# A three-layer feature-crossing network on eight cores: layer 1 factors loaded whole, fewer units shuffled, and new orders on every engine

### Which function is being tuned?

```python
def _L0_rec_ref(embeddings, W0, W1, W2):
    x0 = embeddings                                   # (512, 32, 16): 32 rows gathered from 32 tables for each sample
    xk = x0
    outs = []
    for W in (W0, W1, W2):                            # W0 (32, 32, 64), W1 and W2 (32, 64, 64)
        xk = jax.nn.relu(jnp.einsum('bmd,bhd,mhk->bkd', x0, xk, W))
        outs.append(jnp.sum(xk, axis=2))
    return jnp.concatenate(outs, axis=1)
...
h = jnp.concatenate([z, dense_ctx], axis=1)           # (512, 208)
h = jnp.maximum(h @ W_top1 + b_top1, 0.0)             # 512 wide
h = jnp.maximum(h @ W_top2 + b_top2, 0.0)             # 256 wide
y = h @ W_top3
```

### What does the change do?

- `left1` of B and C is loaded whole, with all four shifts (512 KB each), as that of D was; before, one shift was loaded (128 KB) and VectorE made the other three with six shuffles in all.
- Seven units of `x_bc` are shuffled in place of nine, so nine are loaded in place of seven; a unit is loaded by one DMA in place of two, and `x_rep` by two in place of four.
- The product of layer 1 of chunk D goes from GpSimd to VectorE. VectorE has 22 large products in place of 23, GpSimd 13 in place of 12.
- `w2` is loaded right after `w1`. `left1` of D is loaded behind all units of `x_bc`; before, four units were loaded after it.
- Three warm-up products stand on TensorE behind the arrival of `x_rep` of B, in place of none.
- All lists of products, contractions, evacuations and sums are in a new order; (1, C), (2, A) and (2, D) are kept in SBUF in place of (1, B) and (1, D).

```diff
 DVE_PRODUCTS = FIRST_TILES + [
-    unit(2, A_, 3), unit(2, A_, 1), unit(2, C_, 0), unit(2, A_, 2), unit(2, C_, 1), unit(2, B_, 3), unit(2, C_, 3),
-    unit(2, C_, 2), unit(3, A_, 1), unit(3, A_, 0), unit(2, D_, 3), unit(3, A_, 3), unit(3, A_, 2), unit(2, D_, 1),
-    unit(3, C_, 0), unit(3, C_, 1), unit(3, C_, 3), unit(3, B_, 3), unit(3, C_, 2), unit(3, D_, 0), unit(3, D_, 1),
-    unit(3, D_, 2), unit(3, D_, 3)]
+    unit(2, A_, 1), unit(2, A_, 3), unit(2, B_, 2), unit(2, C_, 3), unit(2, B_, 3), unit(1, D_, 0), unit(2, B_, 1),
+    unit(2, B_, 0), unit(2, C_, 1), unit(2, D_, 2), unit(2, D_, 3), unit(2, D_, 0), unit(2, D_, 1), unit(3, B_, 2),
+    unit(3, C_, 3), unit(3, B_, 1), unit(3, C_, 1), unit(3, C_, 0), unit(3, B_, 3), unit(3, C_, 2), unit(3, D_, 2),
+    unit(3, D_, 0)]
 POOL_PRODUCTS = [
-    unit(1, B_, 0), unit(1, C_, 0), unit(2, A_, 0), unit(2, B_, 2), unit(2, B_, 0), unit(1, D_, 0), unit(2, B_, 1),
-    unit(2, D_, 2), unit(2, D_, 0), unit(3, B_, 0), unit(3, B_, 2), unit(3, B_, 1)]
+    unit(1, B_, 0), unit(1, C_, 0), unit(2, A_, 0), unit(2, A_, 2), unit(2, C_, 2), unit(3, A_, 3), unit(2, C_, 0),
+    unit(3, A_, 2), unit(3, A_, 0), unit(3, A_, 1), unit(3, B_, 0), unit(3, D_, 1), unit(3, D_, 3)]
...
-SHUFFLED = [unit(2, A_, 2), unit(2, A_, 0), unit(2, A_, 3), unit(2, A_, 1), unit(2, B_, 3), unit(2, B_, 0), unit(2, C_, 1), unit(2, C_, 0), unit(2, C_, 3)]
-
-TURNED = (B_, C_,)
+SHUFFLED = [unit(2, A_, 3), unit(2, A_, 1), unit(2, A_, 0), unit(2, C_, 3), unit(2, A_, 2), unit(2, C_, 2), unit(2, D_, 3)]
+
+TURNED = ()
...
-KEPT = [(1, A_), (1, B_), (1, D_), (2, B_)]
+KEPT = [(1, A_), (1, C_), (2, A_), (2, B_), (2, D_)]
...
-WARM_UPS = (7, 0)
+WARM_UPS = (7, 3)
...
             def load(c, u):
                 x = unit(2, c, u)
                 sp.wait_ge(s_stored[c], 16 * 2)
-                for q in range(2):
-                    run = x_dram[c, q * T2 + x[2]:q * T2 + x[2] + x[3], :].rearrange("t n -> (t n)")
-                    sp.dma_start(x_bc[c][q * H:(q + 1) * H, tiles(x), :].rearrange("p t n -> p (t n)"),
-                                 run.unsqueeze(0).broadcast_to([H, UNIT * CH])).then_inc(s_loaded[x], 16)
+                run = x_dram[c, x[2]:x[2] + x[3], :]
+                spread = bass.AP(run.tensor, run.offset, [[T2 * CH, 2], [0, H], [1, UNIT * CH]])
+                sp.dma_start(x_bc[c][:, tiles(x), :].rearrange("p t n -> p (t n)"), spread).then_inc(s_loaded[x], 16)
...
             sp.dma_start(w1_sb[:], w1).then_inc(s_w[1], 16)
+            sp.wait_ge(s_gathered[A_], 16 * CHUNK_GATHERS)
+            sp.dma_start(w2_sb[:], w2).then_inc(s_w[2], 16)
             store(sp, B_, (1,))
-            load_left1(sp, B_, (2, 3))
-            load_rep(sp, B_, (2, 3))
+            load_left1(sp, B_, (1,))
             store(sp, C_, (1,))
+            load_rep(sp, B_, (1,))
+            load(B_, 3)
+            load_rep(sp, C_, (1,))
+            load_left1(sp, C_, (1,))
+            store(sp, D_)
+            load(C_, 0)
             load(B_, 2)
-            load_left1(sp, C_, (2, 3))
-            load_rep(sp, C_, (2, 3))
-            store(sp, D_)
+            load(C_, 1)
             load(B_, 1)
-            load(D_, 3)
-            load_left1(sp, D_)
+            load(B_, 0)
+            load(D_, 2)
             load_rep(sp, D_)
-            load(C_, 2)
-            load(D_, 2)
-            sp.dma_start(w2_sb[:], w2).then_inc(s_w[2], 16)
             load(D_, 0)
             load(D_, 1)
+            load_left1(sp, D_)
             sp.dma_start(tower_sb[:], tower).then_inc(s_wt, 16)
...
             store(act, B_, (0,))
-            load_rep(act, B_, (0, 1))
-            load_left1(act, B_, (0, 1))
             store(act, C_, (0,))
-            load_left1(act, C_, (0, 1))
-            load_rep(act, C_, (0, 1))
+            load_rep(act, B_, (0,))
+            load_left1(act, B_, (0,))
+            load_rep(act, C_, (0,))
+            load_left1(act, C_, (0,))
+            square(C_)
+            evacuate(1, A_)
             square(B_)
-            evacuate(1, A_)
...
-            shuffle(unit(2, A_, 2))
-            shuffle(unit(2, A_, 0))
             shuffle(unit(2, A_, 3))
             shuffle(unit(2, A_, 1))
-            shuffle(unit(2, B_, 3))
-            turn_left1(B_)
-            shuffle(unit(2, B_, 0))
-            turn_left1(C_)
-            shuffle(unit(2, C_, 1))
+            shuffle(unit(2, A_, 0))
+            shuffle(unit(2, C_, 3))
+            shuffle(unit(2, A_, 2))
+            shuffle(unit(2, C_, 2))
+            multiply(unit(2, A_, 1))
             multiply(unit(2, A_, 3))
-            multiply(unit(2, A_, 1))
...
+            multiply(unit(2, B_, 2))
+            multiply(unit(2, C_, 3))
+            multiply(unit(2, B_, 3))
+            shuffle(unit(2, D_, 3))
+            multiply(unit(1, D_, 0))
+            multiply(unit(2, B_, 1))
+            sum_dims(1, C_)
+            sum_dims(1, B_)
+            multiply(unit(2, B_, 0))
+            multiply(unit(2, C_, 1))
+            multiply(unit(2, D_, 2))
...
```

More of the change, by code:

```diff
@@ L58 @@
-    unit(3, B_, 1), unit(3, D_, 0), unit(3, C_, 2), unit(3, B_, 3), unit(3, D_, 2), unit(3, D_, 1), unit(3, D_, 3)]
+    unit(1, B_, 0), unit(1, C_, 0), unit(2, A_, 1), unit(2, A_, 0), unit(2, A_, 3), unit(2, A_, 2), unit(2, C_, 3),
+    unit(2, B_, 2), unit(2, C_, 2), unit(2, B_, 3), unit(1, D_, 0), unit(3, A_, 3), unit(2, B_, 1), unit(2, C_, 0),
+    unit(2, B_, 0), unit(2, C_, 1), unit(2, D_, 2), unit(3, A_, 2), unit(2, D_, 3), unit(3, A_, 0), unit(2, D_, 0),
+    unit(3, A_, 1), unit(2, D_, 1), unit(3, C_, 3), unit(3, B_, 2), unit(3, C_, 1), unit(3, B_, 0), unit(3, C_, 0),
@@ L59 @@
+    unit(3, B_, 1), unit(3, D_, 1), unit(3, C_, 2), unit(3, B_, 3), unit(3, D_, 3), unit(3, D_, 2), unit(3, D_, 0)]
 assert sorted(CONTRACTIONS) == sorted(DVE_PRODUCTS + POOL_PRODUCTS)
 DVE_SLOTS, POOL_SLOTS = 10, 5
-SHUFFLED = [unit(2, A_, 2), unit(2, A_, 0), unit(2, A_, 3), unit(2, A_, 1), unit(2, B_, 3), unit(2, B_, 0), unit(2, C_, 1), unit(2, C_, 0), unit(2, C_, 3)]
-TURNED = (B_, C_,)
+SHUFFLED = [unit(2, A_, 3), unit(2, A_, 1), unit(2, A_, 0), unit(2, C_, 3), unit(2, A_, 2), unit(2, C_, 2), unit(2, D_, 3)]
@@ L80 @@
 FROM_SBUF = [(0, A_), (0, B_)]
-KEPT = [(1, A_), (1, B_), (1, D_), (2, B_)]
-SUMS12 = [(1, A_), (1, B_), (1, C_), (1, D_), (2, D_), (2, A_), (2, B_), (2, C_)]
+KEPT = [(1, A_), (1, C_), (2, A_), (2, B_), (2, D_)]
+SUMS12 = [(1, C_), (1, B_), (1, A_), (1, D_), (2, C_), (2, B_), (2, A_), (2, D_)]
 FILL_BANKS = (2, 3, 5, 6)
@@ L251, in wait_x_bc @@
             else:
-                eng.wait_ge(s_loaded[unit_of(x)], 16 * 2)
+                eng.wait_ge(s_loaded[unit_of(x)], 16)
         def wait_x_rep(eng, c):
-            eng.wait_ge(s_xrep[c], 1 if c == A_ else 16 * GROUPS)
+            eng.wait_ge(s_xrep[c], 1 if c == A_ else 16 * 2)
         def rectified(layer, c):
@@ L286, in wait_left1 @@
             else:
-                eng.wait_ge(s_left1[c], 16 * GROUPS)
+                eng.wait_ge(s_left1[c], 16 * (2 if c in TURNED else GROUPS))
         def store(eng, c, copies=(0, 1)):
@@ L294, in store, with load_rep, load_left1 @@
                 eng.dma_start(by_group, x4[c][:]).then_inc(s_stored[c], 16)
-        def load_rep(eng, c, groups=range(GROUPS)):
+        def load_rep(eng, c, halves=(0, 1)):
             eng.wait_ge(s_stored[c], 16 * 2)
[L299 to L303, removed]
+            for h in halves:
+                run = x_dram[c, h * T2:h * T2 + M, :]
+                twice = bass.AP(run.tensor, run.offset, [[0, 2], [CH, M], [1, CH]])
+                eng.dma_start(x_rep[c][h * H:(h + 1) * H, :], twice).then_inc(s_xrep[c], 16)
+        def load_left1(eng, c, halves=(0, 1)):
             eng.wait_ge(s_stored[c], 16 * 2)
-            for q in groups:
-                first = q // 2 * T2 + 1 + q
+            for h in halves:
+                first = h * (T2 + 2) + 1
                 if c in TURNED:
-                    eng.dma_start(left1[c][q * M:(q + 1) * M, 0, :], x_dram[c, first:first + M, :]
-                                  ).then_inc(s_left1[c], 16)
-                else:
-                    run = x_dram[c, first:first + M, :]
-                    shifts = bass.AP(run.tensor, run.offset, [[CH, M], [GROUPS * CH, SHIFT_TILES], [1, CH]])
-                    eng.dma_start(left1[c][q * M:(q + 1) * M, :, :], shifts).then_inc(s_left1[c], 16)
+                    run = x_dram[c, first:first + M, :]
+                    runs = bass.AP(run.tensor, run.offset, [[CH, 2], [CH, M], [1, CH]])
+                    eng.dma_start(left1[c][h * H:(h + 1) * H, 0, :], runs).then_inc(s_left1[c], 16)
+                else:
+                    for q in (0, 1):
+                        run = x_dram[c, first + q:first + q + M, :]
+                        shifts = bass.AP(run.tensor, run.offset, [[CH, M], [GROUPS * CH, SHIFT_TILES], [1, CH]])
+                        eng.dma_start(left1[c][(2 * h + q) * M:(2 * h + q + 1) * M, :, :], shifts).then_inc(s_left1[c], 16)
```

(88 more changed lines are left out.)

### Where does the old version spend its time?

The page is one execution under the profiler, slowest core; times in us unless marked ns, Lnnn a source line. Parts: engine busy times, 40 slices in busy tenths (PEclk is TensorE's granted clock), DMA queues, the critical chain, the costliest instruction groups (busy, mean ns, idle before and its releaser), DMA issues.

```text
span 78.6 us, 1496 instructions; the slowest of 8 cores (75.0 to 78.6 us)
## 1 busy us (share of the span) xinstructions
PE 53.1 (68%) x462; PEld 39.5 (50%) x462; DVE 50.2 (64%) x134; ACT 14.8 (19%) x44; POOL 44.0 (56%) x33
## 2 busy tenths in 40 slices
PE   0999959300000000098999999999989699999970
PEld 0444256200000000086699997769946466899850
DVE  3002028982022099799945999989369999999440
ACT  3400012000000260005215042617200500030211
POOL 1187878778780002979999099497999920000000
PEclk9999999998555555555556999999999999999999
DMA  0851137022411595269989999999940000000000
GB/s 0 167 144 23 8 94 185 5 46 46 104 22 22 171 127 105 69 135 188 142 132 305 238 177 142 292 265 254 340 105 13 0 8 0 0 0 0 0 8 0
DMA packets 4820, 8.03 MB, mean 102 GB/s; under 512 B 1915, under 2 KB 3324, under 8 KB 4812
## 3 DMA queue, kind: packets, MB, share of 16 engines
q1 hardware_dynamic: 3652, 7.47, 41.9%
q0 software_dynamic: 512, 0.13, 2.4%
q10 hardware_dynamic: 648, 0.33, 1.8%
HBM read 7.73 MB, written 0.20 MB: 101 GB/s over the span
## 4 chain that ended last, share of the span: by engine, by line
issue 30%; SPq 27%; PE 19%; DMA 18%; DVE 2%; DVEq 1%; ACT 0%; ACTq 0%
DMA x_bc<-x_dram 15%; PE banks L646 9%; SPq L329 9%; SPq L301 6%; PE banks L648 5%; DMA x_dram<-x 3%; SPq L314 3%; SPq L294 3%; SPq L309 2%; PE banks L701 2%; DVE z L521 2%; PE banks L696 1%; PE banks L752 1%; SPq L326 1%; SPq L291 1%
## 5 line engine op out<-in xcount | busy, mean ns | idle before, releaser
L521 DVE TENSOR_TENSOR z<-x_bc,banks 128x1024 f32<-128x1024 f32 x23 | 26.8, 1210 | 4.3 <-ACT banks L419 2.1
L646 PE MATMUL banks<-z,w_sb 128*64 128x256 f32 x128 | 22.2, 380 | 1.0 <-DVE z L521 1.0
L387 POOL TENSOR_TENSOR zp<-x_bc,xk 128x1024 f32<-128x1024 f32 x9 | 21.1, 2363 | 1.6 <-ACT xk L419 1.1
L371 POOL DMA_INDIRECT x<-table_dram,rows x16 | 15.5, 969 | 4.9 <-issue 4.0
L646 PEld LDWEIGHTS banks<-z,w_sb 128*64 128x64 f32 x128 | 14.1, 137 | 3.9 <-issue 2.1
L495 DVE STREAM_SHUFFLE x_bc<-x_rep 128x256 f32<-128x256 f32 x36 | 13.2, 441 | 4.5 <-issue 4.5
L648 PE MATMUL banks<-squares,early_sb 32*64 32x128 f32 x16 | 2.2, 365 | 18.9 <-POOL zp L387 18.9
L646 PE MATMUL banks<-zp,w_sb 128*64 128x256 f32 x64 | 14.8, 380 | 0.0
L387 POOL TENSOR_TENSOR zp<-left,x_rep 128x1024 f32<-128x1024 f32 x3 | 7.1, 2362 | 10.1 <-DVE left L486 8.0
L648 PEld LDWEIGHTS banks<-squares,early_sb 32*64 32x64 f32 x16 | 1.0, 165 | 20.2 <-issue 20.2
L646 PEld LDWEIGHTS banks<-zp,w_sb 128*64 128x64 f32 x64 | 8.5, 137 | 1.9
(11 more groups left out here) (43 smaller groups left out, 30.5 us busy)
## 6 DMA issues: line engine op xcount, KB each, us to landing
x_bc<-x_dram SPq DMA_DIRECT2D x14, 256.0 KB, 7.1
w_sb<-w_dram SPq DMA_DIRECT2D x2, 512.0 KB, 10.5
tower_sb<-tower_dram SPq DMA_DIRECT2D x1, 866.0 KB
early_sb<-early_dram SPq DMA_DIRECT2D x1, 610.0 KB
left<-x_dram SPq DMA_DIRECT2D x4, 128.0 KB, 7.7
x<-table_dram,rows POOLq DMA_INDIRECT x16
x_rep<-x_dram SPq DMA_DIRECT2D x8, 32.0 KB, 6.6
wt1b_sb<-wt1b_dram SPq DMA_DIRECT2D x1, 160.0 KB
```

The source lines that it names most:

```text
L371: nc.gpsimd.indirect_dma_start(x4[c][:, i * D:(i + 1) * D], None, table, bass.IndirectOffsetOnAxis(rows[:, n:n + 1], axis=0)).then_inc(s_g ...
L387: nc.gpsimd.tensor_tensor(z_slot(x), left, right.unsqueeze(1).broadcast_to([P, x[3], CH]), ALU.mult).then_inc(s_zp, 1)
L521: nc.vector.tensor_tensor(z_slot(x), left, right.unsqueeze(1).broadcast_to([P, x[3], CH]), ALU.mult).then_inc(s_z, 1)
L646: return nc.tensor.matmul(acc(layer, c, 0), w, z_tile, start=first, stop=last)
```

### What were the times without the change?

| what | value |
|---|---|
| median of 3 runs | 80.78 us (80.47 to 82.26) |
| the profiled execution's own time | 80.19 us |
| its span, slowest core | 78.6 us (cores: 75.0 to 78.6 us) |
| TensorE busy | 53.1 us, 68% |
| VectorE busy | 50.2 us, 64% |
| GpSimd busy | 44.0 us, 56% |
| ScalarE busy | 14.8 us, 19% |
| moved by DMA | 8.03 MB in 4820 packets, mean 102 GB/s |

### What was expected?

VectorE's list, with TensorE's close beside, was taken to bound the kernel from 35 us; a late D product moved its last product from 70.9 to 73.5 us, +2 us on 80.8: forecast 82.4 us, 8 in 10 between 78.3 and 85.8.

### Did it help?

The edit cost 108.4% of the run time.

The kernel after takes 167.9 us (median of 4 runs, 167.7 to 168.3) against 80.6 us before: a ratio of 2.084, 95% interval 2.073 to 2.095. The profiled span is 166.1 us in place of 78.6.

What follows compares the result with a forecast made beforehand.

Steps and rivals of the forecast that it cites:

- Direction: slower: Whole kernel: 82.4 us forecast, with chance 0.46 of slower by over 2%, 0.26 within 2%, 0.28 faster by over 2%.
- The transfer term: DMA before D's layer 1 product: 5.6 MB behind about 26 us take 24.5 us, so it starts near 51 us.
- Merged requests let the transfers start a little earlier: DMA issue: merged issues allow an earlier transfer start, making the +2 us a little less.
- VectorE's list meets the layer 1 product of D sixth, and its factors come last: VectorE's list: reaches that product at about 43 us, then idles some 8 us for factors loaded behind all units.
- the sum: Whole kernel: lighter VectorE list against later transfers, together +2 us on a median of 80.8 us.
- From that product to the end of the last large one 22.5 us: VectorE after D's layer 1 product: 17 products at 1.16 us and eight sums at 0.35, ending near 73.5 us.
- VectorE's list gets 6 us lighter: VectorE: fourteen fewer shuffles (4.8 us) and one product (1.16 us); alone, end 2.5 us forward, up to 6 with earlier start.
- The way to the other side: DMA: fewer issues fill engines from 23 us, D's factors land at 46 to 47 us, kernel ends near 78.5 us.

### Why was the prediction wrong?

**The main cause.** The kernel went from 80.6 to 167.9 us because the change writes the source of each 512 KB unit of `x_bc` as 2 halves times 64 copies, and a request written so runs at the rate of 2 of the 16 DMA engines: 52 GB/s at a DMA share of 0.13, some 9.8 us for each of nine units, where the same bytes had moved at up to 250 GB/s with the engines full. With each unit requested by halves, so that each source begins with the 64 copies, and nothing else altered, the kernel takes 98.9 us in place of 167.9: 69 of the 87 us. The same two requests with the 64 copies written as 2 times 32 take 168.9 us, and written as 4 times 16 they take 123.2 us, at a share of 0.26 and 104 GB/s. The leading count of the source is the cause, not the size or the number of requests. The Trainium skill, page "DMA: Bandwidth & Descriptors", section "Why a DMA increments its semaphore by 16 and not by 1", states that the number of engines is the largest number up to 16 that divides the slowest dimension of both sides; the shares of 0.13 and 0.26, near 2/16 and 4/16, agree. Which two engines they are, no run here shows.

**What the rest of the cost is.** Requests for `x_rep` that begin with a count of 2 cost 5.3 us: with them put back too, the kernel takes 93.6 in place of 98.9 us. Requesting D's layer 1 factors and `x_rep` behind the units costs 9.3 us: moved forward, the kernel takes 84.3 in place of 93.6 us. Some 3 to 4 us remain against the kernel before (84.3 and 81.3 us, profiled spans 82.5 and 78.6 us). VectorE's last wait for a unit ends 3.1 us later, at 60.7 in place of 57.7 us, which would be most of it. Whether that comes from the 1.8 MB more or from the new orders wasn't tested. These terms are steps of one descent from 167.9 to 81.3 us, so that they add up proves nothing; each is shown by its own edit, the remainder by none.

**Step by step.**

- *Direction: slower.* Right, but for a small part of the reason. The forecast was 82.4 us, at most 85.8; with all requests as in the kernel before, the rest of the change, the larger volume and the late factors among it, cost 12.7 of the 87 us (93.6 against 80.9).
- *The transfer term: 4.6 MB of units at 250 GB/s and 1 MB of small pieces at 166 GB/s, 24.5 us.* This is the step that failed. The rate was taken from stretches of the kernel before, in which the source of every unit's request begins with 64 copies, and was given to requests that begin with 2. Measured: 52 GB/s. By that rate the nine units alone take 4.72 MB / 53.6 GB/s = 88 us.
- *Merged requests let the transfers start a little earlier.* Wrong, with the sign turned. The queue was full, and SyncE was held up to 9.8 us at one request.
- *VectorE's list meets the layer 1 product of D sixth, and its factors come last.* Right as a mechanism and undersized. The product was forecast at 51 us; it began at 133.4 us, and with all units and `x_rep` requested as in the kernel before at 59.0 us. Of those last 8 us, 5.9 are the start: the sum counted the transfers from 26 us on, and the burst of units began at 31.9 us, since it stands behind the stores of D in SyncE's list, which waited for D's rows and were issued at 30.6 us. From there to the product it was 27.1 us in place of 24.5; why, wasn't tested.
- *From that product to the end of the last large one 22.5 us (17 products and eight sums), and 7.7 us of tail.* 30.2 us forecast. Measured 32.8 us in the kernel after and 33.0 us with all requests as before; VectorE waits in it once, 2.3 and 2.1 us, for an evacuation that the sum left out.
- *VectorE's list gets 6 us lighter.* It did (44.0 in place of 50.2 us busy), but no variant with nine loaded units was faster than the kernel before: in each of them VectorE waited for transfers.
- *The way to the other side: fewer requests fill the DMA engines from 23 us on, and the kernel ends near 78.5 us.* It needed the full rate early. Even with all requests as before, the engines were only 0.57 busy from 30 to 36 us.

### What carries over to other kernels?

When a diff rewrites the pattern of a transfer, read the first count of both sides before taking a rate from the old profile: here a source that began with 2 or 4 had the rate of 2 or 4 DMA engines, and merging two requests into one that begins with 2 cut 250 GB/s to 52. In a profile, an even low GB/s with a DMA share near 2/16 or 4/16, while the issuing engine is held for microseconds at each request, is the sign; a pattern that begins with the 64 copies was the cure. And where engines work their lists in order, the factor that opens a chunk goes ahead of the chunk's bulk: moving 0.66 MB forward gave 9.3 us without a byte less.

### What did the runs show of the hardware that was not expected?

- One DMA engine moved 26 GB/s in pieces of 4 KB, whether two were in use (52 GB/s) or four (104 GB/s), with 159 ns for a piece in both. With all of them in use the rate was 224 to 251 GB/s and not sixteen times as much, 416 GB/s, though their share was 0.95 or more: a piece then took longer, 285 ns on average from 42 to 48 us of the kernel with units requested by halves.
- A few small requests on two engines hold up more than themselves: 256 KB of `x_rep` written with a leading 2 moved GpSimd's first layer 1 product from 28.8 to 33.9 us on the slowest core (the median core: from 27.0 to 30.6 us), and the end by 5.3 us.
- How the 64 copies of one and the same 4 KB run are counted, as 64, as 4 times 16 or as 2 times 32, changed the kernel's time from 98.9 to 123.2 and 168.9 us.
